# Reordered first loads, moved fills and the modulation copied by ScalarE in an attention and expert block

### What is the reference?

```python
mod = (silu(c) @ wmod).reshape(4, 6, 1, 128)
sa, ca, ga, sb, cb, gb = (mod[:, i] for i in range(6))
ga, gb = sign(ga) * max(|ga|, 0.25), sign(gb) * max(|gb|, 0.25)    # sign(0) = 1
h = layernorm(x) * (1 + ca) + sa
scale = h[:, ::256].reshape(b, -1)              # 4 rows of 128 per batch: one factor per key
x = x + ga * (softmax((h @ k.T) * scale[:, None, :]) @ v)      # 512 keys
h = layernorm(x) * (1 + cb) + sb
logits = h @ Wr + br                            # 8 experts, the best 2 kept, softmax over them
out = sum over experts of weight_e * (gelu(h @ W1[e] + b1[e]) @ W2[e] + b2[e])
x = x + gb * out
```

### What was edited?

The transfer of `wm_first` goes from SyncE's queue to ScalarE's, ahead of x, so that `k` is second on SyncE's. Two of the nine fills stand behind the modulation's products. ScalarE copies the modulation from PSUM in place of VectorE. On VectorE the variances of the first half come one step earlier, the sum with epsilon ahead of the factors' normalization, and the variances of the second half behind the first half's normalization.

```diff
-FILL_START, FILL_NORM = 9, 2
+FILL_START, FILL_MOD, FILL_NORM = 7, 2, 2
...
 sp.dma_start(first_sb[:, :], first).then_inc(first_in, 16)
-sp.dma_start(wm_first_sb[:, :], wm_first).then_inc(wm_first_in, 16)
 sp.dma_start(k_sb[:, :, :], k).then_inc(k_in, 16)
...
 mm.then_inc(s["mod_ps"], 1)
+fill(FILL_MOD, ps_fill)
 pe.wait_ge(s["xkh_ready"], 1)
...
+act.dma_start(wm_first_sb[:, :], wm_first).then_inc(wm_first_in, 16)
 act.dma_start(x_sb[:, :, :], x).then_inc(x_in, 16)
...
+act.wait_ge(s["mod_ps"], 1)
+act.activation(mod[:, SA:SA + 1], ps_mod[:, SA * P:SA * P + 1], ACT.Copy)
+act.activation(mod[:, CA:CA + 1], ps_mod[:, CA * P:CA * P + 1], ACT.Copy, bias=1.0).then_inc(s["mod_ready"], 1)
 act.wait_ge(s["kraw_ps"], 1)
...
 statistics(1)
+variances(0)
 statistics(2)
-variances(0)
-
+add_eps(0)
 dve.wait_ge(s["k_rstd"], 1)
 dve.tensor_scalar(xkh[:, :], xk_sb, kmv[:, 0:1], krs[:, 1:2], ALU.subtract, ALU.mult).then_inc(s["xkh_ready"], 1)
-add_eps(0)
 statistics(3)
-variances(1)
-
-dve.wait_ge(s["mod_ps"], 1)
-dve.tensor_copy(mod[:, SA:SA + 1], ps_mod[:, SA * P:SA * P + 1])
-dve.tensor_scalar(mod[:, CA:CA + 1], ps_mod[:, CA * P:CA * P + 1], 1.0, None, ALU.add).then_inc(s["mod_ready"], 1)
-add_eps(1)
 ...
 normalize(0)
+variances(1)
+add_eps(1)
 dve.wait_ge(s["kraw_ready"], 1)
```

### What does the profiler show before the change?

How to read it: one execution, slowest core, us unless ns; L and a number is a source line. 1 busy time by engine, 2 the same in 40 slices (tenths; PEclk the granted TensorE clock), 3 DMA queues, 4 the chain that set the end, 5 groups by cost and what they waited for, 6 DMA issues and landing times.

```text
span 74.8 us, 1430 instructions; the slowest of 8 cores (74.3 to 74.8 us)
## 1 busy us (share of the span) xinstructions
PE 65.4 (87%) x351; PEld 54.4 (73%) x351; DVE 57.1 (76%) x124; ACT 51.9 (69%) x80; POOL 13.2 (18%) x24
## 2 busy tenths in 40 slices
PE   0996899997989489999999999999999999997800
PEld 0995772796977488998888888888888888886700
DVE  0096298987589748979866879999999998759670
ACT  1700417996982999997999999996996996991000
POOL 3035203334474996000000000000000000000000
PEclk9999999999999999999999999999999999999999
DMA  0899999999820002987027968400000000000022
GB/s 0 245 62 311 275 354 324 307 316 344 305 88 9 4 0 70 335 206 234 13 72 231 283 122 277 141 0 0 0 0 0 9 0 4 0 0 0 0 69 71
DMA packets 3911, 9.50 MB, mean 127 GB/s; under 512 B 440, under 2 KB 952, under 8 KB 3904
## 3 DMA queue, kind: packets, MB, share of 16 engines
q1 hardware_dynamic: 3328, 7.58, 33.9%
q0 software_dynamic: 432, 1.57, 7.6%
q10 hardware_dynamic: 144, 0.26, 1.2%
HBM read 9.14 MB, written 0.28 MB: 126 GB/s over the span
## 4 chain that ended last, share of the span: by engine, by line
PE 72%; DMA 8%; DVE 6%; issue 5%; POOL 3%; ACT 1%; SPq 1%; DVEq 0%; ACTq 0%; POOLq 0%
PE ps L384 11%; PE ps L388 10%; PE ps L385 10%; PE ps L416 9%; PE ps L417 9%; PE ps L418 9%; DMA k_sb<-k 8%; PE ps L318 5%; PE ps L285 3%; PE ps L336 3%; POOL wlo L253 2%; DVE splo L737 2%; DVE msk L850 1%; ACT gel L520 1%; POOL rstd L240 1%
## 5 line engine op out<-in xcount | busy, mean ns | idle before, releaser
L520 ACT ACTIVATE gel<-ps,late_sb 128x512 f32<-128x512 f32 (+1 forms) x36 | 21.5, 635 | 3.8 <-PE ps L388 3.6
L737 DVE TENSOR_TENSOR splo<-gel,sphi 128x1024 fp32r<-128x1024 f32 x16 | 19.5, 1222 | 4.0 <-ACT sphi L531 3.9
L531 ACT ACTIVATE sphi<-gel 128x1024 fp32r<-128x1024 f32 x15 | 15.8, 1060 | 1.9
L384 PE MATMUL ps<-h2hi,wlo 128*128 128x512 f32 (+1 forms) x36 | 13.5, 381 | 1.6 <-ACT gel L520 1.3
L416 PE MATMUL ps<-sphi,wlo 128*128 128x512 f32 (+1 forms) x40 | 14.0, 349 | 0.8 <-DVE splo L737 0.8
L417 PE MATMUL ps<-splo,whi 128*128 128x512 f32 (+1 forms) x40 | 13.9, 348 | 0.0
L418 PE MATMUL ps<-sphi,whi 128*128 128x512 f32 (+1 forms) x40 | 13.9, 346 | 0.0
L385 PE MATMUL ps<-h2hi,whi 128*128 128x512 f32 (+1 forms) x36 | 13.1, 369 | 0.0
L388 PE MATMUL ps<-h2lo,whi 128*128 128x512 f32 (+1 forms) x36 | 12.4, 371 | 0.0
L384 PEld LDWEIGHTS ps<-h2hi,wlo 128*128 128x128 f32 x36 | 6.7, 187 | 3.3 <-issue 2.0
L416 PEld LDWEIGHTS ps<-sphi,wlo 128*128 128x128 f32 x40 | 7.5, 189 | 2.1 <-issue 0.9
(11 more groups left out here) (101 smaller groups left out, 74.7 us busy)
## 6 DMA issues: line engine op xcount, KB each, us to landing
wraw<-w SPq DMA_DIRECT2D x8, 512.0 KB, 11.6
gbc<-gates SPq DMA_DIRECT2D x8, 256.0 KB, 6.0
whi<-w POOLq DMA_DIRECT2D x3, 512.0 KB, 6.9
late_sb<-late SPq DMA_DIRECT2D x1, 284.0 KB, 7.1
x_sb<-x ACTq DMA_DIRECT2D x1, 256.0 KB, 2.8
k_sb<-k SPq DMA_DIRECT2D x1, 256.0 KB, 5.6
late_sb<-late SPq DMA_DIRECT2D x1, 256.0 KB, 6.6
out<-outT SPq DMA_DIRECT2D x2, 128.0 KB, 1.8
```

The source lines that it names most:

```text
L384: pe.matmul(ps_u[j][:, c], wlo[:, e, tile(j)], h2hi[:, c], start=True, stop=False)
L520: act.activation(gel[:, e % 2, j, c], ps_u[j][:, c], ACT.Gelu, bias=b1c[:, n:n + 1]).then_inc(s["gel_ready"], 1)
L531: act.activation(split_part(sphi, e, part), split_part(gel, e, part), ACT.Copy).then_inc(s["sp_hi_act"], 1)
L737: dve.tensor_tensor(split_part(splo, e, part), split_part(gel, e, part), split_part(sphi, e, part).bitcast(F32), ALU.subtract).then_inc(s[ ...
```

### How long did it take before?

| what | before |
|---|---|
| time, median of 3 runs | 76.49 us (76.44 to 76.58) |
| the profiled execution: time, span of its slowest core | 76.59 us, 74.8 us |
| spans of cores 0 to 7 | 74.6, 74.5, 74.8, 74.4, 74.3, 74.7, 74.6, 74.5 us |
| busy: TensorE, VectorE, ScalarE, GpSimd | 87%, 76%, 69%, 18% |
| chain that ended last: TensorE, transfers, VectorE | 72%, 8%, 6% |
| issue to landing on core 2: x, wm_first, k, first part of late | 2.8, 2.6, 5.6, 6.6 us |

### What was expected?

The front's TensorE chain up to line 340 was taken to bound the slowest core: core 2 gains at most 0.36 us, core 3 nothing, core 5 0.15, together 0.15 to 0.2 us, giving 76.3 us (range 75.85 to 76.85).

### Faster or slower?

The kernel now needs 10.7% more time.

The changed kernel takes 84.84 us (84.48 to 89.61, 4 runs) against 76.47 us (76.44 to 76.58, 4 runs): a ratio of 1.107, interval 1.103 to 1.111, 8.4 us slower. Seven of the eight cores have spans of 77.0 to 83.0 us in the profiled execution, where before all eight had 74.3 to 74.8.

The account below looks back on a forecast made before the run.

Parts of the forecast that it names:

- The keys' wait on core 2: Front, TensorE before line 340: removing the wait moves core 2's start from 9.12 to 8.76 us, 0.36 us at most.
- x behind 128 KB more on its queue: x's transfer at the front: could hold up kfac, moving core 5's line 340 from 9.21 to about 9.5 us.
- Two fills only move: TensorE's front: two of nine fills, 0.93 us, go behind the modulation; TensorE's own work is not shortened.
- A wait costs its own length: Front waits before line 340: not stated; the sum counts core 2's removed wait as 0.36 us at most.
- A shift at line 340 reaches the end unchanged: Line 340 to the kernel's end: spans follow its start order, so a shift there should reach the end; no separate size.
- The spans follow the order in which the three cores reach line 340: Cores 2, 3, 5: line 340 begins at 9.12, 8.76, 9.21 us; spans 74.8, 74.4, 74.7 us follow that order.
- The rival that the prediction named: Front: moved fills or x behind 128 KB more hold up kfac; time 76.8 us; chance of slower 0.28.

### Why was the prediction wrong?

The forecast was 76.3 us, a gain of 0.15 to 0.2 us. Measured were 84.84 us, a loss of 8.4 us. The main cause is that x's transfer was put behind the first modulation's weights on ScalarE's queue. x then landed 4.5 to 6.8 us after its issue in place of 2.8 to 4.1, TensorE waited up to 3.1 us for the keys' factors, which VectorE normalizes only behind x's statistics, and on five of the eight cores TensorE's granted clock then fell to 0.50 ahead of the first expert. On a chip on which the kernel before takes 78.66 us, these two moved transfers alone took 83.19 us.

Two other parts add to it. With three ScalarE instructions more and nothing else the kernel took 82.05 us on that chip, 3.4 more. With the two fills alone moved away from the start, the slowest of one die's four cores took 76.9 us in place of 74.7 (medians, on another chip). With the transfers and the nine fills put back, and three dummy copies that shift ScalarE's stall elsewhere, those cores took 74.8 us (74.5 to 75.0 in four executions of five, 77.9 in one), so ScalarE's copies as such and VectorE's new order cost nothing that can be seen. The shares do not add up, because the time is that of the slowest core, and undoing one or two of them left medians of 82 to 84 us.

Point by point:

- *The keys' wait on core 2, the slowest, goes away, and TensorE then runs on as it does on core 3.* The wait for the keys did go: that core's chain now begins with x. But core 3's free flow was not to be had. TensorE now waited for what depends on x, on all eight cores (0.54 to 3.07 us).
- *x behind 128 KB more on its queue is only a risk, worth about 0.3 us on the cores that wait for the first transfer.* This was the mis-sized term, and the step that failed first: it stood at nothing in the sum. On core 5, for which it was sized, line 340 came 0.82 us later, and on the slowest core the first scores came 3.23 us later (13.00 against 9.77). No rate of the queues was worked out for it, and the trace before shows that the rate isn't steady: core 2 moved 41 and 29 GB/s in the half microseconds after 4.0 and 4.5 us, and x landed there at about 4.3. After the change x landed 6.0 to 6.8 us after its issue on the four cores whose queues moved only 37 to 163 GB/s between 3.5 and 5 us, and 4.5 to 4.8 us on the other four (244 to 303 GB/s). So where x misses the first burst it waits that stretch out.
- *Two fills only move, 0.93 us of work in either place.* Fills are TensorE products that nothing uses, and they did more than fill time: they kept TensorE busy while the first transfer was late. With seven at the start it waited 0.85 us on one core and 0.22 on another, and the factors' columns behind them took 1.06 us on the one and 0.62 on the other.
- *A wait costs its own length.* This was never said, but the sum rests on it. On the slowest core 1.86 + 2.36 = 4.2 of 8.7 us were lost in and behind stretches in which the granted clock read 0.50, after TensorE had waited 2.61 us the first time and 1.39 us the second. With x as late, six fills more behind the modulation took the kernel from 83.89 to 81.9 us, and the first scores took 1.10 us on all cores, where three had taken 2.05. The Trainium skill (TensorE: Matmul & The Clock Gate, Part 1) states that the low clock is the default and that activity lifts it. These runs agree: work that is thrown away brought the first scores from 2.05 to 1.10 us.
- *A shift at line 340 reaches the end unchanged.* It did not. From the first expert's start to the rest of its second half every core took 6.0 us in place of 4.76, and core 6, which has no trough, ended 1.1 us later in all. ScalarE stalls for about 0.32 us at one place of its stream. With none or one instruction more ahead of it ScalarE waits 0.25 us before it writes the second half's high part, with two or three 0.57, and with five the stall shows one instruction earlier (1.72 us in place of 1.40). VectorE's subtraction behind it is then issued after GpSimd's second one (26.23 against 25.9 us on core 6) and takes 1.27 in place of 0.43 us. The Trainium skill (SBUF — State Buffer, Who interferes with whom) states that a VectorE instruction with two SBUF inputs and a GpSimd instruction that reads SBUF shut each other out, and that the one issued second waits. The rows agree: the long subtraction ends at 27.50 us, just behind GpSimd's at 27.22. Before the change VectorE's came first (25.73 against 25.8 us), and it was GpSimd's pair that was the longer one, 3.58 against 3.31 us.
- *The spans follow the order in which the three cores reach line 340.* They do so only in part: core 5 begins it last (9.21 us), but core 2 has the longest span (74.8 against 74.7 us). Nothing in the loss hangs on this.

The rival that the prediction named, slower through the fills or through x, had the right places and put the time at 76.8 us, 8 us short. Neither the clock nor the queues' slow stretch is in its price.

What stays open: why the queues move so little after the first burst, what ScalarE waits for at that place of its stream, and why TensorE's clock falls behind a wait on one core and not behind an equal one on another. None of these was tried. That the place goes by the count of instructions, and not by time, is shown by its shift with the count, and by the eight cores of the changed kernel, which reach it between 24.8 and 30.1 us and all wait 0.57 us there.

### What carries over to other kernels?

Where TensorE's clock has held through short waits (1.07 us at the longest behind the scores in the kernel before), price a new wait at its length plus what may follow at half the clock, and look at every wait that a moved transfer can make, on the core where it lands last. Where fills bridge a late transfer, look before moving one at what TensorE would wait for in its place. After adding instructions to an engine, even idle ones, compare the waits of that engine further down, since one stall at a fixed place can move into the critical path.

### What did the runs show of the hardware that was not expected?

Three ScalarE copies of 128x1, in a time when ScalarE waits anyway, made the kernel 3.4 us slower (82.05 against 78.7 us).

The view of the granted clock reads 1.00 from the start, ahead of the first change that it records. The records' own times tell more: with the fills alone moved, equal fills took 0.61 us on one core and 1.06 us on another, both under a reading of 1.00.

With three ScalarE copies more, TensorE's wait of 1.39 us, on some cores together with the next one of 0.59, was enough for a fall on six cores of eight, and two cores with the same waits kept their clock. Equal waits are not equal in effect, and with eight cores the one that falls sets the time.
